# Weight loads moved from one common queue to the queue of the engine that uses them

## The diff under test

SP no longer issues the 64 weight loads. ACT issues the first three at its start and each further one, three tiles ahead, right after the scaling that frees its slot. The wait for that slot stays in `load_w`, now on ACT. SP's order of the other loads is as before, without the weights.

```diff
@@ -192,13 +192,6 @@
                 e.dma_start(out=hst[:, 4096 * (g % 4): 4096 * (g % 4 + 1)],
                             in_=t_xk.ap()[g]).then_inc(q_x[g % 4], 16)
 
-            def load_w(i):
-                if i >= 3:
-                    e.wait_ge(s_wf, i - 2)
-                src = t_w0.ap()[i] if i < NCG else t_w1.ap()[(i - NCG) // 2, (i - NCG) % 2]
-                e.dma_start(out=f32_at(RB_WR + 8192 * (i % 3), 2048),
-                            in_=src).then_inc(q_w[i % 3], 16)
-
             def load_xres(i):
                 v, h = vh[i]
                 if i >= 4:
@@ -242,21 +235,16 @@
             load_x(0)
             load_mask(2)
             load_mask(3)
-            load_w(0)
             load_mask(4)
             load_mask(5)
             load_x(1)
             load_mask(6)
             load_mask(7)
-            load_w(1)
             for g in range(2, NCG):
                 load_x(g)
-                load_w(g)
             for v in range(NV0, C):
                 load_mask(2 * v)
-                load_w(NCG + 2 * (v - NV0))
                 load_mask(2 * v + 1)
-                load_w(NCG + 2 * (v - NV0) + 1)
                 load_xres(2 * (v - NV0))
                 load_xres(2 * (v - NV0) + 1)
             for i in range(2 * (C - NV0), 2 * C - 4):
@@ -495,6 +483,13 @@
 
         @blk.scalar
         def _(e):
+            def load_w(i):
+                if i >= 3:
+                    e.wait_ge(s_wf, i - 2)
+                src = t_w0.ap()[i] if i < NCG else t_w1.ap()[(i - NCG) // 2, (i - NCG) % 2]
+                e.dma_start(out=f32_at(RB_WR + 8192 * (i % 3), 2048),
+                            in_=src).then_inc(q_w[i % 3], 16)
+
             def mask_w0(cg):
                 e.wait_ge(q_w[cg % 3], 16 * (cg // 3 + 1))
                 e.wait_ge(s_bm, 8)
@@ -506,6 +501,7 @@
                                       [[40960, 128], [128, 4], [1, 32]])
                         i = e.mul(dst, src, bm[:, 4 * v + b: 4 * v + b + 1])
                 i.then_inc(s_wf, 1)
+                load_w(cg + 3)
 
             def mask_w(v):
                 e.wait_ge(s_g1, 2 * (v - 4) + 2)
@@ -520,6 +516,8 @@
                                       [[40960, 128], [128, C], [1, 32]])
                         i = e.mul(dst, src, bm[:, 4 * v + 2 * j + b: 4 * v + 2 * j + b + 1])
                     i.then_inc(s_wf, 1)
+                    if w + 3 < NCG + 2 * (C - NV0):
+                        load_w(w + 3)
 
             def square(i):
                 v, h = vh[i]
@@ -560,6 +558,8 @@
                 e.activation(junk(i), hct(j, n), AF.Square,
                              accum_out=st2[:, 16 * j + 8 + n: 16 * j + 9 + n]).then_inc(s_q2, 1)
 
+            for i in range(3):
+                load_w(i)
             e.wait_ge(s_cst, 4)
             for cg in range(NCG):
                 mask_w0(cg)
```

## The program it belongs to

```python
x = L0_attn_data                                   # (2, 4096, 4096) f32
block_mask = mask.reshape(nb, 32, kb, 32).sum(axis=(1, 3)) > 0
w_masked = weight * elem_mask                      # block mask repeated to 4096 x 4096
x = layernorm(x + einsum('bsk,nk->bsn', x, w_masked))
w = (unpack4(weight_packed) - zero_point) * scale  # 4096 x 4096
x = layernorm(x + einsum('bsi,oi->bso', x, w) + bias)
```

## The kernel as it stood

| | |
|---|---|
| median of 3 runs | 1087.74 us (1080.79 to 1175.65) |
| profiled execution | 1080.96 us, span of the slowest core 1079.0 us |
| PE busy | 913.7 us, 85% |
| ACT busy | 424.1 us, 39% |
| DVE busy | 512.4 us, 47% |
| DMA, mean | 248 GB/s |
| longest groups of the chain that ended last | loads of masks 34%, matmuls of the second GEMM (L660) 26% |

### One profiled run, no edit

How to read it: one execution, slowest core, us unless ns; L and a number is a source line. 1 busy time by engine, 2 the same in 40 slices (tenths; PEclk the granted TensorE clock), 3 DMA queues, 4 the chain that set the end, 5 groups by cost and what they waited for, 6 DMA issues and landing times.

```text
span 1079.0 us, 12500 instructions; the slowest of 8 cores (1070.5 to 1079.0 us)
## 1 busy us (share of the span) xinstructions
PE 913.7 (85%) x4132; PEld 407.6 (38%) x4132; DVE 512.4 (47%) x691; ACT 424.1 (39%) x549; POOL 155.3 (14%) x133
## 2 busy tenths in 40 slices
PE   0088899999999999967399927599999999999893
PEld 0033344444444444422144413244444444444341
DVE  4422444444444444443387205466464646464654
ACT  0164434433344443333421504653434242524375
POOL 0000133333333333334230000000000000000000
PEclk9999999999999999987799968799999999999897
DMA  8999999999999999998555754154535454454277
GB/s 275 322 347 337 338 334 342 331 343 338 334 339 340 338 339 335 340 332 269 194 149 101 196 145 176 73 214 158 207 135 199 142 185 157 161 181 156 79 312 312
DMA packets 76495, 267.15 MB, mean 248 GB/s; under 512 B 39568, under 2 KB 39568, under 8 KB 48784
## 3 DMA queue, kind: packets, MB, share of 16 engines
q1 hardware_dynamic: 76432, 266.37, 72.8%
HBM read 241.17 MB, written 16.78 MB: 239 GB/s over the span
## 4 chain that ended last, share of the span: by engine, by line
DMA 43%; PE 26%; DVE 9%; SPq 8%; ACT 7%; issue 5%; DVEq 0%; ACTq 0%
DMA ring<-mk 34%; PE ps L660 26%; SPq L237 7%; DVE bmr L314 7%; DMA ring<-pk 6%; DMA ring<-w 2%; DMA ring<-xn 2%; ACT ring L507 2%; ACT ring L538 1%; ACT xbuf L552 1%; ACT ring L624 1%; ACT ring L560 1%; DVE ring L338 1%; DVE hbuf L351 0%; DVE xbuf L387 0%
## 5 line engine op out<-in xcount | busy, mean ns | idle before, releaser
L630 PE MATMUL ps<-xbuf,ring 128*128 128x512 bf16 x2048 | 457.0, 386 | 84.6 <-ACT ring L507 60.7
L660 PE MATMUL ps<-ring,hbuf 128*128 128x512 bf16 x2048 | 451.3, 383 | 44.5 <-ACT ring L538 32.6
L630 PEld LDWEIGHTS ps<-xbuf,ring 128*128 128x128 bf16 x2048 | 201.7, 99 | 339.9 <-issue 110.9
L660 PEld LDWEIGHTS ps<-ring,hbuf 128*128 128x128 bf16 x2048 | 201.5, 99 | 293.9 <-issue 58.2
L314 DVE TENSOR_REDUCE bmr<-ring 128x2 f32<-128x2048 int32 x64 | 146.3, 2286 | 191.9 <-DMA ring<-mk 191.7
L538 ACT CAST ring<-ring 128x2048 bf16<-128x2048 int32 x64 | 120.4, 1896 | 197.3 <-DVE ring L338 144.3
L338 DVE TENSOR_SCALAR ring<-ring,shs 128x2048 int32<-128x2048 int32 x64 | 81.6, 1283 | 202.4 <-DMA ring<-pk 202.4
L521 ACT ACTIVATE ring<-ring,bm 128x1024 bf16<-128x1024 f32 x112 | 122.1, 1138 | 93.5 <-DMA ring<-w 78.9
L303 POOL TENSOR_TENSOR acc<-acc,hbuf 128x512 f32<-128x512 f32 x64 | 74.0, 1156 | 403.7 <-DVE hbuf L331 403.7
L529 ACT ACTIVATE acc<-hbuf 128x512 f32<-128x512 bf16 x64 | 39.8, 623 | 168.1 <-DVE hbuf L331 167.0
L307 POOL TENSOR_TENSOR acc<-acc 128x512 f32<-128x512 f32 x64 | 81.1, 1267 | 7.5 <-ACT acc L529 7.3
(11 more groups left out here) (32 smaller groups left out, 97.1 us busy)
## 6 DMA issues: line engine op xcount, KB each, us to landing
ring<-mk SPq DMA_DIRECT2D x64, 1024.0 KB, 11.6
ring<-w SPq DMA_DIRECT2D x64, 1024.0 KB, 14.2
ring<-pk SPq DMA_DIRECT2D x64, 1024.0 KB, 5.7
hbuf<-xk SPq DMA_DIRECT2D x8, 2048.0 KB, 21.3
ring<-xn SPq DMA_DIRECT2D x64, 256.0 KB, 14.4
out<-ring SPq DMA_DIRECT2D x16, 1024.0 KB, 4.9
acc<-szb SPq DMA_DIRECT2D x8, 768.0 KB, 4.2
xbuf<-hbuf SPq DMA_TRANSPOSE x64, 2.4
```

The costliest lines, as they stand in the source:

```text
L630: i = e.matmul(ps[bank1(v, h)][:, 0:HW], wm_w(v, c), xt(h, c), start=(c == 0), stop=(c == C - 1), skip_group_check=True)
L660: i = e.matmul(ps[BANK2[j]][:, 0:HW], hbuf[:, o: o + 128], slab(v), start=(v == 0), stop=(v == C - 1), skip_group_check=True)
```

## Forecast, written ahead of the run

The kernel was taken as bound by its loads until its last mask is in. The profiled 1081 us less 0 to 4 us, plus 0 to 3 us for new stalls, gave 1080 us, range 1070 to 1091.

## On the chip

The edit hardly moved the run time (+0.47%).

The kernel became slightly slower. The times of the changed kernel over those of the kernel before gave a ratio of 1.0047 (95% interval 1.0035 to 1.0060; medians 1086.82 against 1082.39 us), some 5.1 us. The medians are of all executions of each kernel; the ratio leaves out those in which the cores of one die ran at a lower clock and the time was some per cent longer. In a later set on one chip the same comparison gave 1.0025 (1.0012 to 1.0037; medians 1087.11 against 1084.15 us).

What follows compares the result with a forecast made beforehand.

Steps and rivals of the forecast that it cites:

- stalls of the new order: Waits that the changed order of loads may add anywhere in the kernel: plus 0 to 3 us.
- One gain is real: First 27 us: three weights queued at once lift loads from 275 to 323 GB/s, 1.3 MB, 4 us.
- The premise that an order of loads cannot matter while the engines are full: Loads until the last mask: an earlier weight delays a mask or x tile equally; their sum sets when all are in.
- The rival that the prediction named: Weight queue takes half the bandwidth; PE starves early and at 470 to 520 us; some 25 us lost, 1106 us; slower: 0.08.
- PE's start: At the start, two weight tiles compete with mask 7; first scaling some 2.5 us later, PE's start not on the load-bound path.
- ACT's 64 issues: Weight loads issued on ACT, 0.3 to 0.7 us each, some 32 us on an engine busy 39% of the span.
- The tail: At the end, the same bytes in another order; the chain from last mask to second GEMM stays.

## Looking back

### Why the prediction was wrong

The forecast was 1080 us, at most a little faster: 0 to 4 us won in a start that looked half idle, 0 to 3 us lost to stalls of the new order. The kernel became some 5.1 us slower. That 1086.82 us still lie inside the stated range of 1070 to 1091 us is due to the width of the range and not to the mechanism.

**The main cause.** The change made the kernel 1.0047 times as long (1.0035 to 1.0060), for the most part because the DMA engines ran half dry from 30 to 36 us: 196 GB/s, mean of the cores, against 331 in the kernel before. The first three weights, of which one formerly stood between masks 3 and 4 and two behind mask 7, were loaded at the start; afterwards only masks were left to load there, and these have two slots, each of which DVE must first reduce. The loss of 1.1 MB by 54 us (3.3 us) was not made up before the last mask, which came 6.0 us later. The strongest evidence is the changed kernel with six slots for the first eight masks: it still loads the three weights early and on ACT's queue, that slice is full again (348 GB/s, mean of the cores), and the ratio is 0.9986 (0.9970 to 1.0002) where the changed kernel on the same chip has 1.0025 (1.0012 to 1.0037).

**The step that failed: "One gain is real", 4 us in the first 27 us.** The prediction took the 275 GB/s of that stretch for idle engines while SP stands at mask waits, and let three queued weights fill it. Shorter slices of the kernel before show another thing:

```profile
0.00:6.00 6.00, 0.00 (x0) 0.00 (x0) 0.19 (x4) 0.00 (x0) 2.01 (x5) 1.00 0.52 93
6.00:12.00 6.00, 0.00 (x0) 0.00 (x0) 2.46 (x2) 0.00 (x0) 0.00 (x0) 1.00 1.02 321
12.00:18.00 6.00, 0.00 (x0) 0.00 (x0) 2.45 (x2) 0.00 (x0) 0.00 (x0) 1.00 0.98 315
18.00:27.00 9.00, 0.00 (x0) 0.00 (x0) 6.33 (x4) 0.00 (x0) 0.00 (x0) 1.00 0.98 340
```

The whole shortfall lies in the first 6 us, although two masks and an x tile, 4.2 MB, had been issued by 2.9 us; from 6 us on the engines were full. There was almost nothing to fill: of the 1.3 MB forecast, 0.2 MB were won in the first 27 us (286 against 278 GB/s, means of the cores), and 1.3 MB were lost in the next 27 us (285 against 334).

**The premise that an order of loads cannot matter while the engines are full.** The prediction held that a weight that comes earlier only pushes a mask or an x tile back by as much, and put 0 to 3 us on new stalls without working them out. That holds only as long as some load is queued at every moment. SP stood at a mask slot for 324.6 us in the kernel before, and yet its DMA share, mean of the cores, was 0.99 from 2 to 54 us, with weight 0 queued between masks 3 and 4; in the changed kernel it was 0.91. The prediction read that wait and did not ask what remained queued in it once the weights were gone. With the three weights early in SP's own queue, and no load on ACT, the kernel was 1.0045 times as long (1.0024 to 1.0065) and as dry at 30 to 36 us (194 GB/s), so the place of the loads is enough, without a second queue.

**The rival that the prediction named** was that the weights' queue takes half the bandwidth and PE starves, at 1106 us. The direction was right, the way was not, and the size was five times too large: in 470 to 520 us PE was busy 36.73 us against 34.84, at the same granted clock of 0.80. The queues do share: the reduction of mask 0 began at 8.6 us before and at 15.1 us after, mean of the cores. The Trainium skill, "DMA: Bandwidth & Descriptors", section "Issuing engines are not separate DMA queues", says that loads of all issuing engines run on the same 16 DMA engines and interleave; the delay of mask 0 agrees, as does the rate behind the start, 338 GB/s with one queue or two (54 to 160 us).

**PE's start** was put off the path, and the first scaling, on which it waits, at 2.5 us later. PE's start came 8.9 us later (65.2 against 56.3 us, mean of the cores). That it is off the path holds: with x tiles 1 to 3 queued behind the first weights PE started at 78.3 us and the ratio was 1.0013 (0.9997 to 1.0029), and with six mask slots it started at 61.5 us, still 5 us late, in a kernel no slower than the one before.

**ACT's 64 issues** were put at some 32 us on an engine with time to spare, and they had no weight: 0.33 us for most of them, and with six mask slots the changed kernel (0.9986) is as fast as one with no load on ACT (0.9985).

**The tail** was forecast to stay as it was, and that was right: the chain behind the last mask stayed as it was; the last mask came 6.0 us later and the second GEMM 6.4 us.

**What stays open.** First, the size. The first comparison gave 5.1 us, the second 2.7 us, and six slots gave back 4.0 us, of which some 1.4 us may be a gain of the slots themselves, as the kernel before was not run with them. With x tiles 1 to 3 also on ACT's queue the dry stretch came later and was deeper, 164 GB/s from 54 to 60 us, and yet the ratio was 1.0013: how many us a dry stretch costs is not settled. Of the 1.7 MB by which the changed kernel was behind at 480 us in the first pair of traces, 1.1 MB are the start and 0.6 MB fell between 160 and 480 us, at 335 to 337 GB/s against 338. A further loss behind the start does not need a second queue: with the three weights early in SP's one queue the kernel was also behind by some 1.7 MB at 480 us, 1.1 MB of them by 54 us, against the kernel before on the same chip. What takes the rest is open. Second, the stream of weights on ACT's queue by itself, with the first eight on SP, cost 1.0057 (1.0034 to 1.0080) and had its own short stretch from 120 to 132 us, while the full change with six mask slots has none and costs nothing; that this short stretch is the reason in that kernel was not tested. With only the start on ACT (1.0019, 1.0002 to 1.0037) and only the weights from the fourth on moved to ACT (1.0018, 0.9999 to 1.0037), each part costs little, and the two do not tell which part the loss is of.

### What to carry to other kernels

Where loads set the pace, an early load is not always free: it can be work taken from a later moment at which nothing else is ready to go. Before loads leave a common order, list for each wait of that order which loads would still be queued while it lasts; where there are none, give the waiting stream more slots, here in space that is not yet in use. And cut a stretch with a low share into finer slices before reading a gap in it: an average over 27 us hid that the whole gap was the first 6.

### What the runs showed of the hardware

The loads of a core share one rate whatever queue they come from: with three weights of 1.05 MB on a second queue, masks 0 and 1 were reduced at 15.1 and 21.7 us in place of 8.6 and 12.3 (means of the cores), while all loads together moved 306 to 341 GB/s from 6 to 24 us in either kernel. The comparisons were less alike than expected: the kernel before had medians of 1082.4, 1084.8, 1094.6 and 1084.2 us, and its trace in the set with 1094.6 us moved 332 to 333 GB/s from 160 to 480 us where the first moved 338.
